# A power of a constant on GpSimd behind every second pair of indirect DMAs

**Profile.** The page is one execution under the profiler, slowest core; times in us unless marked ns, Lnnn a source line. Parts: engine busy times, 40 slices in busy tenths (PEclk is TensorE's granted clock), DMA queues, the critical chain, the costliest instruction groups (busy, mean ns, idle before and its releaser), DMA issues.

```text
span 969.8 us, 16931 instructions
## 1 busy us (share of the span) xinstructions
PE 738.1 (76%) x4672; PEld 440.1 (45%) x4672; DVE 577.2 (60%) x1652; ACT 507.0 (52%) x948; POOL 350.2 (36%) x378
## 2 busy tenths in 40 slices
PE   3552666997799798759969589989898899928651
PEld 2541234564455465426635345545555545514321
DVE  7388936433477776748958378768765543305424
ACT  6458622632368768448866387856763343303210
POOL 4548750003303361560543245434233000174443
PEclk9765879999799999989989799999999999969776
DMA  9922367665646686676846378778697756747557
GB/s 341 406 70 87 99 154 155 127 130 141 142 91 125 148 163 129 153 171 116 164 114 136 106 130 151 146 141 175 138 187 150 163 120 133 163 118 152 125 132 248
DMA packets 322273, 146.45 MB, mean 151 GB/s; under 512 B 290061, under 2 KB 311181, under 8 KB 321421
## 3 DMA queue, kind: packets, MB, share of 16 engines
q1 hardware_dynamic: 309037, 99.22, 49.8%
q0 software_dynamic: 13152, 46.15, 15.5%
HBM read 33.89 MB, written 41.94 MB: 78 GB/s over the span
## 4 chain that ended last, share of the span: by engine, by line
PE 32%; DVE 14%; issue 14%; SPq 11%; DMA 9%; ACT 8%; another core or an unknown queue 8%; POOL 4%; POOLq 0%; ACTq 0%; DVEq 0%
PE B L1108 18%; PE B L1120 10%; SPq L984 3%; SPq L949 3%; POOL hs L879 3%; DMA t_gh<-t_gp 2%; DVE t_th L1630 2%; DMA t_W<-t_W 1%; PE B L1172 1%; SPq L992 1%; DMA t_ph<-t_p 1%; DVE t_X L1645 1%; DVE t_W L1405 1%; SPq L962 1%
## 5 line engine op out<-in xcount | busy, mean ns | idle before, releaser
L1108 PE MATMUL B<-t_W,t_ht 128*128 x1704 | 410.7, 390 | 68.0 <-issue 29.9
L1108 PEld LDWEIGHTS B<-t_W,t_ht 128*128 128x128 f16 x1704 | 168.6, 100 | 256.9 <-issue 99.3
L1630 DVE SCALAR_TENSOR_TENSOR t_th<-B,t_K,t_th 128x512 f32<-128x512 f32 x142 | 106.0, 747 | 169.0 <-PE B L1108 79.2
L1120 PE MATMUL B<-t_W,t_gh 128*128 x1140 | 151.5, 285 | 52.4 <-ACT t_W L1252 25.6
L1236 ACT ACTIVATE t_th<-B,t_K 128x512 f32<-128x512 f32 x142 | 96.9, 684 | 124.3 <-PE B L1108 55.6
L1120 PEld LDWEIGHTS B<-t_W,t_gh 128*128 128x128 f16 x1140 | 112.6, 102 | 92.6 <-issue 66.5
L900 POOL DMA_INDIRECT t_hp<-ys,t_POSY x64 | 64.9, 1013 | 241.6 <-DMA ys<-t_W 203.5
L879 POOL DMA_INDIRECT hs<-t_s,t_POS x112 | 117.3, 1047 | 75.8 <-DVE t_POS L1533 45.5
L1252 ACT ACTIVATE t_W<-B 128x256 f32<-128x256 f32 x142 | 53.4, 377 | 150.4 <-PE B L1120 76.9
L1636 DVE TENSOR_TENSOR t_gp<-t_th,t_gp 128x512 f16<-128x512 f32 x95 | 66.2, 699 | 64.9 <-ACT t_gp L1245 36.9
L866 POOL TENSOR_TENSOR t_ve<-t_ve,t_mhalf 128x4 f32<-128x4 f32 x24 | 28.1, 1172 | 179.4 <-DVE t_ve L1445 179.3
(11 more groups left out here) (202 smaller groups left out, 906.8 us busy)
## 6 DMA issues: line engine op xcount, KB each, us to landing
ys<-t_W SPq DMA_DIRECT2D x142, 128.0 KB
t_W<-wk POOLq DMA_DIRECT2D x6, 2048.0 KB, 10.9
t_X<-x SPq DMA_DIRECT2D x8, 512.0 KB, 7.6
out<-t_X SPq DMA_DIRECT2D x7, 512.0 KB
hs<-t_ph SPq DMA_DIRECT2D x18, 128.0 KB, 1.9
t_ht<-hs SPq DMA_TRANSPOSE x142
hs<-t_s,t_POS POOLq DMA_INDIRECT x112
t_gh<-t_gp SPq DMA_TRANSPOSE x95
```

What stands on the lines that cost most here:

```text
L1108: t = eng.matmul(B[b][:], HT[n % 3][:, (2 * hl + db) * 128:(2 * hl + db) * 128 + 128], W16[:, bass.ds(expert[n] * 4096 + (db * 2048 + wl * ...
L1120: t = eng.matmul(B[b][:, 0:256], GH[n % 3][:, gl, fb * 128:fb * 128 + 128], W16[:, bass.ds(expert[n] * 2048 + (W2OFF + wl * 1024 + fb * 25 ...
L1630: eng.scalar_tensor_tensor(out=th[:], in0=B[b1][:], scalar=K[:, 7:8], in1=th[:], op0=ALU.mult, op1=ALU.mult).then_inc(free[b1], 1)
```

**Old kernel.**

- median of three runs: 953.24 us
- the three runs: 952.32, 953.24 and 969.10 us
- span of the profiled execution: 969.8 us
- mean granted TensorE clock in it: 0.905
- PE busy: 738.1 us (76%)
- DVE (VectorE) busy: 577.2 us (60%)
- ACT (ScalarE) busy: 507.0 us (52%)
- POOL (GpSimd) busy: 350.2 us (36%), 378 instructions

**Task.**

```python
def _L0_ffn_ref(x, gate_w, w1, w2, w3):
    scores = jnp.einsum('td,ed->te', xf, gate_w)
    probs = jax.nn.softmax(scores.astype(jnp.float32), axis=-1)
    weights, idx = jax.lax.top_k(probs, TOP_K)          # 2 of 8 experts
    weights = weights / jnp.sum(weights, axis=-1, keepdims=True)
    x1 = jax.nn.silu(jnp.einsum('td,efd->tef', xf, w1))
    x3 = jnp.einsum('td,efd->tef', xf, w3)
    out_all = jnp.einsum('tef,edf->ted', x1 * x3, w2)
    expert_outs = jnp.take_along_axis(out_all, idx[:, :, None], axis=1)
    result = jnp.einsum('tkd,tk->td', expert_outs, weights)
...
x = x + 0.5 * _L0_ffn_ref(_layernorm(x, axis=-1), ...)
x = x + _L0_attn_ref(_layernorm(x, axis=-1), ...)
x = x + 0.5 * _L0_ffn_ref(_layernorm(x, axis=-1), ...)
```

**Modification.** After each pair of scatters and each pair of gathers a function `rest` is called. At every second call GpSimd waits for the power that it issued before, and raises the 128x4 constant `mhalf` (-0.5 everywhere) to the power of itself into a new buffer, `idle`, that nothing reads. The operation is the one that `root` does on the same shape.

```diff
+        idle = sb("idle", [128, 4], F32)
...
+        s_space = sem("s_space")
...
+            space = Tick(s_space)
+            pairs = [0]
+
+            def rest():
+                pairs[0] += 1
+                if pairs[0] % 2:
+                    return
+                e.wait_ge(s_space, space.n)
+                space.on(eng.tensor_tensor(idle[:], mhalf[:], mhalf[:], ALU.pow))
+
             for kind, key in P.order:
...
                         eng.indirect_dma_start(
                             hs_d[L], bass.IndirectOffsetOnAxis(ap=POS[:, k, t:t + 1], axis=0),
                             S16[slot][:, j % 4, :], None).then_inc(d_sc[slot], 16)
+                    rest()
...
                         eng.indirect_dma_start(
                             yg[:, k, :], None, ys_d[L][0:128 * last + 128, :],
                             bass.IndirectOffsetOnAxis(ap=POSY[:, k, tile:tile + 1], axis=0)).then_inc(sem_g, 16)
+                    rest()
```

**Outcome.** The kernel now needs 6.0% less time.

The kernel took 898.21 us (median of three runs, 896.53 to 901.73) against 953.24 us: the ratio is 0.9401, with a 95% interval of 0.9323 to 0.9479. It became faster by 6%, and the prediction of 963 us (953 to 977) missed it on the wrong side. The profiled execution of the change took 896.53 us, with a span of 894.5 us and a mean granted clock of 0.932.

What follows compares the result with a forecast made beforehand. The prediction took TensorE to set the pace over the whole kernel, not GpSimd. It added 8 us at the start and 2 us in the tail to 953 us, giving 963 us, with a range of 953 to 977 us.

Steps and rivals of the forecast that it cites:

- the change removes nothing: Whole kernel: the powers take no existing cost away, so the forecast only adds 8 and 2 us to 953 us.
- The price of a power: On GpSimd: each added power costs 1.17 us, as the same operation does now; 64 make 75 us.
- Seven powers on the path at the start: Before the last router's power at 85.37 us: seven added powers delay the expert layer's start by 8 us.
- The end of the first layer's scatters: Start: moves from 138 to about 157 us, gating the tenth and later tiles; nothing added, TensorE being still busy.
- the 91 us of idle time on GpSimd: Middle, between GpSimd's work at 138 and 229 us: this and similar idle times swallow the powers, adding nothing.
- The tail: Last gathers: the chain holds the last one's landing of 4.32 us, not its issue; powers add 2 us.
- The rival that the prediction named for the other side: Start: later scatters starve TensorE, 16 powers at 1.5 us add 24 us, total 979 us; slower by over 2%: 0.22.

**Why the prediction was wrong.**

The prediction came to 963 us by saying that the change removes nothing and only adds 64 operations to GpSimd, 8 us of them on the path at the start and 2 us in the tail. The step that failed is "the change removes nothing": the powers take away a delay in what TensorE reports, and this is worth far more than they add; the span is 66 us shorter than that of a run which leaves out the powers alone.

**The main cause.** When GpSimd issues indirect DMAs one after the other, 0.3 us apart, the other engines learn of many matmuls 3 to 17 us after the end that the profile gives them. With the power left out but its buffer and semaphore kept, the kernel took 960.81 us and 57 of TensorE's semaphore increments came over 3 us after the modelled end of their matmul; with the powers it took 898.21 us and 6 did. ScalarE, VectorE and the loads stand still for that time, the matmuls that need their results too. With a pause of about 1 us behind every fourth DMA this all but ends. That it is the pause, and not the power, is shown by seven short memsets in its place, 1.08 us together: 902.32 us with 7 late increments. One memset of 0.12 us, which fits into the usual 0.3 us between two DMAs and so makes no pause, left the time at 0.9917 of before, and a power behind every eighth DMA at 0.9919. So it takes a real pause, and one behind every eight DMAs is not enough.

**Point by point.**

- The price of a power was foreseen as 1.17 us and 75 us in all; it measured 1.12 us and 71.8 us. That was right.
- Seven powers on the path at the start were to cost 8 us. Seven were issued there, but the start became shorter: ScalarE began to copy out the result of the tenth expert tile at 166.0 us against 177.6 us without powers. In the profile of before GpSimd waits 12.48 us for VectorE in front of a power of the kernel's own at 61.17 us; this wait stood in the prediction's rows and was left unquestioned. It was itself the result of held-up matmuls and fell away: earlier VectorE had stood idle for 15.92 us, until 51.00 us, before the router's step that reads their result, though they had ended by their rows at 36.18 and 39.47 us; their increments rose at 45.95 and 50.91 us.
- The end of the first layer's scatters was to move to about 157 us. The last one started at 140.79 us, against 137.41 us before: GpSimd gained at its waits nearly what the powers took. The sum also counted 16 powers in front of it; there are 15, as the sixteenth comes behind the last pair.
- In the middle the 91 us of idle time on GpSimd were to swallow the powers at no gain. They did swallow them, but this stretch, from the tenth expert tile to the 111th, gained most, 34.0 of 66 us. The gathers of the first layer and the scatters of the second are trains too: 38 of the 57 late increments of the run without powers belong to matmuls of this stretch, and 1 of the 6 with powers.
- The tail was to lose 2 us. It gained 20.4 us: in the 37 us from the first of the last gathers TensorE was busy for 32.53 us in place of the 16.88 us without powers.
- The rival that the prediction named for the other side, TensorE starved by a later end of the scatters, at 979 us, did not come about. A time below 953 us was given 4 chances in 100 for a gain over 2%, with no mechanism for it.

The sign was in the profile of before: VectorE, ScalarE and TensorE stood idle most of the time while GpSimd worked through the first gathers of the second layer, and waits of ScalarE's and VectorE's consumers of matmuls ended in "remote" (a semaphore ended the wait and no instruction ended near it). These are VectorE's step of the router, a late group of matmuls, and VectorE's step that reads the result of that group:

```profile
51.00 0.29 DVE L1469 TENSOR_REDUCE t_rta<-B 128x64 f32<-128x128 f32 x1 [15.92 <-remote]
...
859.41 2.74 PE L1108 MATMUL B<-t_W,t_ht 128*128 x6 [9.41 <-ACT t_th L1236]
...
873.38 0.75 DVE L1630 SCALAR_TENSOR_TENSOR t_th<-B,t_K,t_th 128x512 f32<-128x512 f32 x1 [23.94 <-remote]
```

The group was done by its row at 862.15 us, 11 us before VectorE started. An idle time that neither a finished producer nor a DMA explains is a cost to be explained before a sum is made.

Part of the gain is the clock. In the same 37 us the granted clock of TensorE was 0.95 with the powers and 0.70 without; six matmuls of one half tile took 2.74 us at a granted clock of 0.50, after TensorE had waited 6.55 us (without powers, at 847.42 us), and 1.46 us at 1.00, when it came straight from other matmuls (with powers, at 800.95 us). TensorE's busy time fell from 744.2 to 717.6 us for the same 4672 matmuls. The Trainium skill, "TensorE: Matmul & The Clock Gate", section "Part 1: The HAM clock gate (the "warmup" mystery)", gives two levels, 1.2 and 2.4 GHz; 2.74 against 1.46 us agrees roughly with one of each.

**Pauses have a price.** With a wait for the landing of every second pair of DMAs in place of the power only 2 increments were over 3 us late, yet the kernel took 964.36 us: GpSimd waited 14.8 us for one landing at the start, and its last 64 gathers took 119 us from first to last in place of 98 us, about as long as without any pause (118 us). The powers are long enough to let TensorE's reports out and short enough not to delay the gathers.

**What stays open.** No run shows where in the chip the reports are held: whether the matmuls themselves end late (their ends are modelled in the profile) or the increments wait behind something of the indirect DMAs. Of the three engines looked at it is TensorE alone whose increments came late, and most of the late ones rose within 4.6 us after the end of a train, but 14 of 57 rose while the train still ran. Nor is it shown that the breaks count and not the mean pace: in the first 24 gathers of the second layer a DMA began every 1.26 us without pauses and with the single memset, every 1.38 us with a power behind every eighth, 1.53 us with the change, 1.60 us with seven memsets and 1.92 us with the wait for the landing, and no run spread the same time evenly over all DMAs. The idle time between two DMAs that is enough lies above 0.3 us and at or below the 1.3 us of the change, and the longest harmless train between four and eight DMAs; nothing in between was tried.

**What to carry to other kernels.**

Where GpSimd issues many indirect DMAs in a row while TensorE works, break the row: a pause of about 1 us behind every four was worth 6% here, and a power and seven memsets did equally well in it. Don't wait for the landing to make the pause if GpSimd's own pace counts. And when several engines stand idle at once and their waits end in "remote" or "issue", set the rise of the semaphore against the end of its producer before you trust the idle time as slack.

**What was not expected of the hardware.**

- TensorE's semaphore increments were up to 17.25 us late in the run without powers, around trains of indirect DMAs from GpSimd; those of ScalarE and VectorE came about 0.01 us (median) after their instruction.
- Three late increments of matmuls that ended, by their rows, over 9 us apart came about 0.2 us apart, after the train.
- A power of a 128x4 tile (1.04 us undisturbed) costs GpSimd as much as seven memsets of it (1.07 to 1.08 us), and a single memset (0.12 us) fits into the 0.3 us between two indirect DMAs without moving the second.
